# fc2's partial sums added by accumulating DMAs instead of by GpSimd's own additions

**Trace summary.** How to read it: one execution, slowest core, us unless ns; L and a number is a source line. 1 busy time by engine, 2 the same in 40 slices (tenths; PEclk the granted TensorE clock), 3 DMA queues, 4 the chain that set the end, 5 groups by cost and what they waited for, 6 DMA issues and landing times.

```text
span 2295.6 us, 32183 instructions
## 1 busy us (share of the span) xinstructions
PE 2125.9 (93%) x10112; PEld 933.6 (41%) x10112; DVE 1845.3 (80%) x2882; ACT 1618.0 (70%) x3217; POOL 1244.5 (54%) x975
## 2 busy tenths in 40 slices
PE   5879999999999999999999999999999999997977
PEld 2334443434444343444434444343444434343432
DVE  6568788897878889787887978889787888976777
ACT  2556777768677676777768777676867768676656
POOL 0335636466463655646466463646636375564746
PEclk8899999999999999999999999999999999998989
DMA  4310000001010000101000000000101000000100
GB/s 156 134 59 1 29 10 37 19 19 37 1 47 10 28 28 19 38 1 47 10 28 29 19 28 10 28 29 19 38 1 47 10 28 29 19 19 1 38 2 36
DMA packets 14825, 68.15 MB, mean 30 GB/s; under 512 B 1936, under 2 KB 2576, under 8 KB 9408
## 3 DMA queue, kind: packets, MB, share of 16 engines
q1 hardware_dynamic: 14656, 66.10, 8.1%
HBM read 49.32 MB, written 16.78 MB: 29 GB/s over the span
## 4 chain that ended last, share of the span: by engine, by line
PE 70%; DVE 13%; issue 10%; ACT 5%; POOL 1%; DMA 1%; DVEq 0%; ACTq 0%; POOLq 0%; SPq 0%
PE work L986 8%; PE work L987 8%; PE work L988 8%; PE work L1083 8%; PE work L1071 7%; PE work L1072 7%; PE work L1084 7%; DVE ffn_tmp L769 4%; PE acc L988 4%; PE acc L986 4%; PE acc L987 4%; DVE conv_acc L709 3%; DVE zT L789 2%; PE work L1105 1%; PE work L1117 1%
## 5 line engine op out<-in xcount | busy, mean ns | idle before, releaser
L769 DVE SCALAR_TENSOR_TENSOR ffn_tmp<-work,par,ffn_tmp 128x512 f32<-128x512 f32 x768 | 572.2, 745 | 147.9 <-PE work L1072 121.6
L924 POOL TENSOR_TENSOR zT<-zT,tmp 128x512 f32<-128x512 f32 x416 | 541.4, 1310 | 219.9 <-ACT tmp L510 216.4
L917 POOL TENSOR_TENSOR f_ring<-ffn_tmp,f_ring 128x512 f16<-128x512 f32 x256 | 314.1, 1227 | 462.5 <-ACT f_ring L495 462.4
L789 DVE SCALAR_TENSOR_TENSOR zT<-work,par,zT 128x512 f32<-128x512 f32 x544 | 403.8, 743 | 147.4 <-PE work L1084 147.3
L510 ACT ACTIVATE tmp<-work,par 128x512 f32<-128x512 f32 x416 | 284.0, 683 | 281.7 <-PE work L1084 281.3
L1083 PE MATMUL work<-f_ring,q 128*128 128x512 f16 x1024 | 390.4, 381 | 55.1 <-DVE ffn_tmp L769 41.1
L986 PE MATMUL work<-xT_ring,win 128*128 128x512 f16 x1024 | 393.3, 384 | 40.2 <-DVE xT_ring L688 19.9
L1071 PE MATMUL work<-nT,q 128*128 128x512 f16 x1024 | 391.5, 382 | 22.1 <-ACT zT L503 8.0
L987 PE MATMUL work<-xT_ring,win 128*128 128x512 f16 x1024 | 392.5, 383 | 0.0
L988 PE MATMUL work<-xT_ring,win 128*128 128x512 f16 x1024 | 392.1, 383 | 0.0
L1072 PE MATMUL work<-nT,q 128*128 128x512 f16 x1024 | 390.4, 381 | 0.0
(11 more groups left out here) (87 smaller groups left out, 2897.2 us busy)
## 6 DMA issues: line engine op xcount, KB each, us to landing
conv_acc<-xT_dram SPq DMA_DIRECT2D x32, 512.0 KB, 3.7
xr<-x_dram SPq DMA_DIRECT2D x16, 1024.0 KB, 4.9
out_dram<-x1b SPq DMA_DIRECT2D x15, 1024.0 KB, 3.8
x1b<-q_dram SPq DMA_DIRECT2D x4, 1024.0 KB, 4.8
ffn_tmp<-q_dram SPq DMA_DIRECT2D x4, 1024.0 KB, 4.9
x1b<-win_dram SPq DMA_DIRECT2D x2, 1024.0 KB, 8.1
ffn_tmp<-win_dram SPq DMA_DIRECT2D x2, 1024.0 KB, 6.4
x1b<-wout_dram SPq DMA_DIRECT2D x1, 1024.0 KB, 4.8
```

What stands on the lines that cost most here:

```text
L769: nc.vector.scalar_tensor_tensor(fa[:, s % 2, :], bank(c, "fc1", (s, g))[:, :], col(COL_S1 + KD * s + g), fa[:, s % 2, :], ALU.mult, ALU.a ...
L789: nc.vector.scalar_tensor_tensor(zT[:, m, :], src[:, :], scale, zT[:, m, :], ALU.mult, ALU.add).then_inc(s_zd, 1)
L917: nc.gpsimd.tensor_tensor(f_ring[:, s % 3, 1, :], fs[:, s % 2, :], f_ring[:, s % 3, 0, :], ALU.subtract).then_inc(s_flo, 1)
L924: nc.gpsimd.tensor_tensor(zT[:, m, :], zT[:, m, :], tmp[:, m - 2, :], ALU.add).then_inc(s_zp, 1)
```

**Old kernel.**

- median of 3 runs: 2296.9 us (2295.44 to 2297.74)
- the profiled execution: 2297.38 us, its span 2295.6 us
- TensorE busy: 2125.9 us (93%)
- VectorE busy: 1845.3 us (80%)
- ScalarE busy: 1618.0 us (70%)
- GpSimd busy: 1244.5 us (54%)
- chain that ended last: TensorE 70%, VectorE 13%, issue 10%, ScalarE 5%, GpSimd 1%
- transfers, mean: 30 GB/s

**Computes.**

```
w1 = dequant(fc1_q, fc1_scales, 128)       # 512 x 2048
w2 = dequant(fc2_q, fc2_scales, 128)       # 2048 x 512, 16 groups of 128 inputs
y = silu(hf @ w1 + fc1_bias)
z = y @ w2 + fc2_bias                      # a sum over 16 groups, each with its own scale
return residual + 0.5 * z
```

**Change tried.** The addition on GpSimd becomes a DMA that GpSimd issues, from tmp to zT, both in SBUF, with an addition at the destination. The one semaphore that counted the additions becomes two, one for each m, and each DMA raises its own by 16. All waits on the additions are changed to fit.

```
--- before.py
+++ after.py
@@ -123,7 +123,7 @@
 
 def n_zadd(k, m):
 
-    return sum(not on_dve(*q) for q in FC2[KD:KD * k + m + 1])
+    return 16 * sum(not on_dve(q, m) for q in range(1, k + 1))
 
 
 def step_products(s, i):
@@ -150,7 +150,8 @@
 ORDER_LAST = [item for item in ORDER if item[0] in ("fc1", "fc2")]
 BANK_LAST = {item: n % 4 for n, item in enumerate(ORDER_LAST)}
 
-N_ZDVE, N_ZACT, N_ZADD = n_zdve(KF - 1, 2), n_zact(KF - 1, 3), n_zadd(KF - 1, 3)
+N_ZDVE, N_ZACT = n_zdve(KF - 1, 2), n_zact(KF - 1, 3)
+N_ZADD = {m: n_zadd(KF - 1, m) for m in (2, 3)}
 
 
 def seq_block_kernel(nc, xT_d, x_d, win_d, wout_d, q1_d, q2_d, par_d, bout_d, b2_d, a_d, ct_d,
@@ -277,7 +278,7 @@
         s_p2 = sem("fc2_psum")
         s_zd = sem("fc2_read_dve")
         s_za = sem("fc2_read_act")
-        s_zp = sem("fc2_added_pool")
+        s_zp = {m: sem(f"fc2_added_dma{m}") for m in (2, 3)}
         s_zt_ps = sem("fc2_turned_psum")
         s_r2 = sem("residual2_sum")
         s_on = sem("out_ready")
@@ -466,7 +467,8 @@
                     act.wait_ge(s_nlo, nth(c, 4, k - 1))
                 else:
                     if ran(c - 1):
-                        act.wait_ge(s_zp, nth(c - 1, N_ZADD, N_ZADD))
+                        act.wait_ge(s_zp[2], nth(c - 1, N_ZADD[2], N_ZADD[2]))
+                        act.wait_ge(s_zp[3], nth(c - 1, N_ZADD[3], N_ZADD[3]))
                 src = work[1 + k % 2]
                 nc.scalar.activation(nT[:, 0, k, :], src[:, :], ACT.Identity,
                                      bias=col(COL_BET + k), scale=col(COL_GAM + k)).then_inc(s_nhi, 1)
@@ -506,7 +508,7 @@
                     if k == 1:
                         act.wait_ge(s_nlo, nth(c, 4, 4))
                     else:
-                        act.wait_ge(s_zp, nth(c, N_ZADD, n_zadd(k - 1, m)))
+                        act.wait_ge(s_zp[m], nth(c, N_ZADD[m], n_zadd(k - 1, m)))
                     nc.scalar.activation(tmp[:, m - 2, :], bank(c, "fc2", (k, m))[:, :], ACT.Copy,
                                          scale=col(COL_S2 + KD * k + m)).then_inc(s_za, 1)
 
@@ -783,7 +785,7 @@
                 if k == 1 and not on_dve(0, m):
                     dve.wait_ge(s_za, nth(c, N_ZACT, n_zact(0, m)))
                 elif not on_dve(k - 1, m):
-                    dve.wait_ge(s_zp, nth(c, N_ZADD, n_zadd(k - 1, m)))
+                    dve.wait_ge(s_zp[m], nth(c, N_ZADD[m], n_zadd(k - 1, m)))
                 else:
                     dve.wait_ge(s_zd, nth(c, N_ZDVE, n_zdve(k - 1, m)))
                 nc.vector.scalar_tensor_tensor(zT[:, m, :], src[:, :], scale, zT[:, m, :],
@@ -920,8 +922,8 @@
             def fc2_add(c, k, m):
                 pool.wait_ge(s_za, nth(c, N_ZACT, n_zact(k, m)))
                 if k >= 2:
-                    pool.wait_ge(s_zp, nth(c, N_ZADD, n_zadd(k - 1, m)))
-                nc.gpsimd.tensor_tensor(zT[:, m, :], zT[:, m, :], tmp[:, m - 2, :], ALU.add).then_inc(s_zp, 1)
+                    pool.wait_ge(s_zp[m], nth(c, N_ZADD[m], n_zadd(k - 1, m)))
+                pool.dma_start(zT[:, m, :], tmp[:, m - 2, :], accum_op=ALU.add).then_inc(s_zp[m], 16)
 
             def gate(c, e):
 
@@ -1010,7 +1012,8 @@
             def turn_back(R, t):
 
                 pe.wait_ge(s_zd, nth(R.d, N_ZDVE, N_ZDVE))
-                pe.wait_ge(s_zp, nth(R.d, N_ZADD, N_ZADD))
+                for m in (2, 3):
+                    pe.wait_ge(s_zp[m], nth(R.d, N_ZADD[m], N_ZADD[m]))
                 if R.has_b:
                     pe.wait_ge(s_r, nth(R.b, 4, t + 1))
                 else:
```

**After the run.** The edit cost 4.2% of the run time.

The kernel after takes 2392.8 us (median of 4 runs, 2389.2 to 2397.1) against 2296.2 us before (also four runs; the 2296.9 us above is the median of three of them): 1.0423 times as long, 95% interval 1.0401 to 1.0445, or 96.6 us more. The profiled execution's span went from 2295.6 to 2392.5 us. The forecast was 2269 us.

What follows compares the result with a forecast made beforehand. TensorE was taken to set the pace, with VectorE setting part of each round. 2296.9 us minus 28 us of TensorE's waits behind VectorE gave 2269 us, 8 times in 10 between 2240 and 2440 us.

Steps and rivals of the forecast that it cites:

- the cost of one loop: Loop through tmp: ScalarE's read 0.67 us, GpSimd's issue 1 us, landing 3.7 us, 5.4 us in all.
- fits in 6.3 us, with 0.9 us to spare: Even stretch: the 5.4 us loop through tmp is shorter than the 6.3 us between two of ScalarE's reads.
- a few us in all: End of a round, where steps are shorter: some waits will show, a few us in all.
- the 28 us given back by VectorE: TensorE's 61 us waiting behind VectorE's scaled additions and splitting of x: 28 us go as GpSimd stretches VectorE less.
- The rival named in the prediction: Loop takes 7.3 us, ScalarE holds banks longer in some 14 steps of 16 rounds: 224 us, about 2490 us; no own chance.

**Why the prediction was wrong.**

**The measured outcome.** The kernel became 96.6 us slower (2296.2 to 2392.8 us), and the main cause is that ScalarE has to wait for the landing of an accumulating DMA before it may overwrite the buffer that the DMA reads: with the same DMAs reading a constant instead, and no such wait, the kernel took 2330.1 us, 62.7 us less. The other 33.9 us are what the DMAs cost more than the additions that they replace. Taking away further things in turn, DMAs of 16 KB in place of 256 KB gave 2322.1 us, 8 us less, and no additions, issues or waits of GpSimd at all 2243.9 us, another 78 us less. The kernel before gains 52 us when its additions are left out. So the change saved 52 us of additions and paid 63 us for ScalarE's waits, 8 us for bytes and 78 us for issuing and for GpSimd's waits on the sum: 149 - 52 = 97 us. The split holds for this order of taking away.

The forecast of 2269 us was 124 us too low, by two steps of about the same size: ScalarE's waits were put at a few us and cost 62.7 us, and the rest was put at a gain of 28 us and was a loss of 34 us.

**Right in kind, too high: the cost of one loop.** The loop is ScalarE's read into a buffer, GpSimd's issue of the DMA and its landing, after which the next read may start. The prediction put it at 5.4 us against 6.3 us between two reads: 0.67 us for the read, 1 us for the issue, which was a guess, and 3.7 us to landing. Measured: 0.87 us for the issue, 3.2 us to landing, which includes the issue, and 4.26 us from read to read where nothing else separated them. The Trainium skill, "DMA: Bandwidth & Descriptors", section "Anatomy of one DMA — SWDGE (gpsimd) path", gives about 2.0 us plus the bytes at 436 GB/s, by which 256 KB would take an estimated 2.6 us; here 16 KB took 2.1 us, which agrees, and 256 KB 3.2 us, so that the part that grows with the bytes was about twice as slow for an accumulating DMA within SBUF. The measurement decides.

**Wrong: the loop "fits in 6.3 us, with 0.9 us to spare".** This was the step that failed on ScalarE's side. The interval was taken from one pair of reads in the even stretch and held for the round. The loop did not fit in two places of every round.

- At step 12 of the 18 of a round the landing itself was not 3.2 us but 7.6 us, because SyncE's load of 1024 KB had been issued 0.42 us after the DMA. The prediction had no term for transfers that meet. ScalarE waited 2.6 us, and each round lost 2.3 us; with the load cut to 64 KB the kernel took 2360.4 us, 32 us less.
- At the end of a round, where no fc1 products stand between the fc2 products, two reads were 2.26 us apart before. ScalarE waited there in every round, 1.9 us in most, where the prediction had "a few us in all". With the last three groups' additions of each round given back to GpSimd's own instruction the kernel took 2355.7 us, 37 us less, but that took away three issues too: with ScalarE's waits alone gone, in the kernel whose DMAs read a constant, the end of a round came down by 1.0 us of the 3.2 us that it had grown. Of the rest another 1.5 us went when GpSimd's issues were moved, which is the part that goes with VectorE instructions held there. So the 37 us and the 32 us are not shares of the 62.7 us.

In the last round there is little other work between fc2's products, and ScalarE waited at 17 of its 26 reads. The time from the start of that round to the end grew by 12.4 us, of which 6.4 us were gone without ScalarE's waits.

**Wrong: the 28 us given back by VectorE.** That GpSimd's additions stretch VectorE's instructions was right, and 28 us was too little: without them the kernel is 52 us faster, with the five steps 4 to 8 at 35.18 us for 38.47. The step that failed was that a DMA in the addition's place would leave this gain. It left none: 38.52 us. Where before several instructions of a round were stretched by 0.3 to 1 us each, now three places in a round had one that took 2.6 to 3.1 us, in most rounds one of only four columns. Each started during a DMA issue or up to 0.34 us behind it and ended with, or at most 0.56 us behind, the second of two GpSimd instructions that stood gapless behind the issue. It is the issuing and not the transfer: with 16 KB DMAs they stayed (2322.1 us). With the issues moved to the end of GpSimd's step they were gone from those three places, a new one came at step 4, and the kernel took 2292.4 us, 29.7 us less. In that run TensorE, idle for 2.26 us behind the new one, had its granted clock at 1.2 GHz for 3.4 us in 11 rounds, which cost an estimated 19 us, so that the place of the issues was worth more than the 29.7 us.

The Trainium skill, "SBUF — State Buffer", section "Who interferes with whom", says that a VectorE instruction with two SBUF inputs contends with a GpSimd instruction that reads SBUF, and that the second of the two is blocked until the first is done. The stretched convolution steps of the full rounds before, 1.06 to 1.69 us for 0.73, agree with one such wait each. After, the wait went on over two GpSimd instructions in a row, 3.08 us for 0.16, which is more than one instruction's wait.

**The other side.** The rival named in the prediction, an accumulating DMA several times slower than a load, did not come about; its way, ScalarE holding its banks 1 us longer at each step, is close to what happened, but at two places of a round and by about 2 us each.

Left open: a second pair of tmp buffers would part ScalarE's writing from the landing in a kernel that computes the whole sum. It has no measured time, as it does not fit beside the other buffers: with it, 4576 B of each partition of SBUF were left for a buffer of 6144 B. The 78 us of issuing and GpSimd's waits were not split further than the one moved order shows.

**What to carry to other kernels.**

A latency that fits the typical interval of a loop has to fit its shortest one: list the intervals of the waiting instruction over a whole round, and see what other transfers start within the flight (here one load cost 32 us). A DMA issued by a compute engine is not free for that engine: here it took 0.87 us of GpSimd, and VectorE's instructions were still held behind it (3.08 us for 0.16). Before moving work off an engine, run the kernel with the work left out; that gives the most that can be gained (52 us here) to set against the new latency.

**What the runs showed of the hardware.**

- An accumulating DMA of 256 KB from SBUF to SBUF, 128 rows of 2 KB, took 3.2 us from the start of its issue to landing, 3.1 at least and 10.2 at most; one of 16 KB took 2.1 us. Its issue held GpSimd for 0.87 us, and 0.87 us with 16 KB too (medians).
- Such a DMA with a load of 1024 KB issued 0.42 us after it landed after 7.6 us, over twice as late. With that load cut to 64 KB step 12 took 5.60 us for 7.94.
- A VectorE instruction of four columns, 162 ns in the median, took 3.08 us when it started at a DMA issue with two GpSimd instructions gapless behind it, and 669 ns at most once the issues stood elsewhere. Before the change, with three gapless GpSimd instructions and no issue beside it, it took 1.22 us.
- In the run with the issues moved, TensorE was idle for 2.26 us and its granted clock then stood at 1.2 GHz for 3.4 us, with matmuls of 0.63 us for 0.38; in two rounds the same idle time was not followed by this. It cost 1.7 us a round.
